# Attention b's score and value matmuls cut into quadrants of the array, their sums in two banks, and attention a's bias added by DMA

## The chip, the cores and the metric

One NeuronCore of one Trainium2 chip runs the whole program. The metric is device time in microseconds (us), from start to end of one execution; the number of a kernel is the median of its runs. The engines are named as in the profile: PE is TensorE (PEld its weight loads), DVE is VectorE, ACT is ScalarE, POOL is GpSimd, SP is SyncE, which here only issues DMAs.

## The reference, cut to what matters

```python
x = x + attn_a(layernorm(x), ...)        # 8 batches x 256 tokens x 128 features, 16 heads of 8
x = x + ffn(layernorm(x), ...)           # 8 experts, one for each token
x = x + attn_b(layernorm(x), W_K, W_Q, W_V, W_O)
x = x + ffn(layernorm(x), ...)

def attn_a(...):                          # ends in
    return out @ Wo.T + bo

def attn_b(x, W_K, W_Q, W_V, W_O):        # 16 heads of 64
    K, Q, V = projections of x            # biph
    scores = einsum('biph,biqh->biqp', K, Q)
    scores = where(tril, scores, NEG_INF) # query q sees keys p <= q
    attn = softmax(scores / sqrt(64))
    z = einsum('biph,biqp->biqh', V, attn)
    return einsum('bqf,df->bqd', z_flat, W_O)
```

Everything is float32. Attention b is causal: of the 256 keys, a query of the first 64 needs only the first 64.

## The kernel before, in words

The program is written in five instruction streams, one for each engine, with semaphores between them; the order in each stream is the order of the code. The stages are attention a (to about 91 us), the first feed-forward part with its sorting of tokens by expert (to about 180 us), attention b (to about 460 us) and the second feed-forward part. In attention b's last batches the routing of the second feed-forward part is woven in, by a table (`DUE`) that says after which step a piece of it is done.

Attention b runs over 8 batches with 4 steps each. A step (b, j), numbered n = 4b + j from -3 to 31, works on four heads, as two pairs x = 0 and x = 1, each pair on 128 partitions, one head in the rows 0 to 63 and the other in 64 to 127. Step n on PE does, in this order:

- S: `scores_b` of step n+1 for x = 0 and 1 (line 961). For each tile t of 128 queries and each head of the pair, one matmul with 64 rows and 128 columns: 128 keys are streamed for t = 0, 256 for t = 1. So 8 matmuls, into four PSUM banks (2x + head).
- T0: `turn_p` of step n, x = 0 (line 991): six transposes of the weights p, three for each head.
- J0: `project_qk` of step n+2, x = 0 (line 920): q and k of the pair, 2 matmuls over 256 tokens, into bank 4 (`jb`).
- V: `project_v` (line 927): a quarter of the values of a batch, one matmul of 512 columns into bank 7 (`bank[2]`).
- T1 and J1: the same as T0 and J0 for x = 1. J1 uses bank 4 again.
- for j = 0 also the output projection of the batch before (line 937, 16 matmuls), for j = 1 the transposes of the next batch's input (line 911).
- W: `values_b` of step n (line 1004): 8 matmuls with 128 rows (keys) and 64 columns (one head's values), 256 or 128 queries streamed, into bank 7.

DVE in step n: `copy_z` of step n-1 (line 1413, bank 7 into zT, 128x512), the reciprocal of the sums for x = 1 (line 1435), a wait for the whole of S (`scored`), four masked maxima of x = 0 (line 1426, in place in PSUM), `copy_qk` of J0 (line 1408), three maxima of x = 1, a copy of transposed weights (line 1417), the last maximum, the reciprocal of x = 0, for j = 1 the copy of the transposed input (line 1403), `copy_qk` of J1. What `DUE` adds comes behind that.

ACT in step n: two copies of transposed weights (line 658), exponentials with their sums for x = 0, head 0 (line 649, PSUM into SBUF), the copy of V (line 663), another copy of weights, the exponentials of head 1 and of x = 1, and then what `DUE` adds. POOL multiplies the exponentials by the reciprocals (line 512), two instructions for each x, and T0 and T1 wait for them.

Each matmul of float32 is two passes, two MATMUL records and two LDWEIGHTS in the profile, which stand one behind the other in the program. Semaphores that matter here: `b_s` (S done), `b_mx` (maxima), `b_qk` (qk copied), `b_j` (projected), `b_pv` (W done), `b_z` (zT written), `b_vp` (V done). V waits for `b_z` of the step before, since both use bank 7.

In attention a, eight rounds r of `out_a` (line 772) multiply the weighted values by Wo. Each pair of rounds shares a bank, and the first of a pair starts with a matmul of one row, 512 columns, that writes the bias (line 761); `residual_a` (line 1161, DVE) then adds the bank to xres. Between two rounds PE expands the attention weights (line 751), DVE multiplies them with the values (line 1146 and 1153), and POOL adds up the products (line 456).

## Time and profile before

| what | value |
|---|---|
| median of 3 runs | 532.01 us (531.11 to 533.39) |
| the profiled execution | 533.75 us, its span 532.0 us |
| mean granted TensorE clock | 0.926 of 2.4 GHz |
| PE, DVE, ACT, POOL busy over the span | 84%, 71%, 46%, 45% |
| attention b's steps in the steady part | 7.0 us (j = 2, 3), 7.2 (j = 1), 10.7 (j = 0) |

A line of the profile names the line of the code, the engine, the operation, what it writes and reads (`ps` is PSUM, `vT` holds the exponentials in attention b, `prod` holds zT, the transposed weights and the values), the shape and a count. In a timeline the first number is the start in us from the span's start, the second the time until the last of the merged records ended; records of the next group may overlap with it. A bracket gives the idle time of that engine just before and who ended it. Ends of matmuls are modelled, so their starts are the better measure.

### The profile page before, as it was taken

The numbers are of one execution on the slowest core, as the hardware profiler recorded it, in microseconds if no ns is written. First come the engines' busy times: TensorE is split into PE (matmuls) and PEld (weight loads), VectorE is DVE, ScalarE is ACT, GpSimd is POOL, SyncE is SP. The second block draws the span as 40 slices with busy tenths as digits, with TensorE's granted clock in tenths as the row PEclk, the third lists the DMA queues.
The fourth block names the chain that finished last, engine by engine and source line by source line (L and its number), as shares of the span: only waits on it lengthen the run. The fifth ranks groups of instructions, "written<-read, shape, count | busy, mean of one in ns | idle before, by whom it ended". The sixth has DMA issues, their size and how long they took to land.

```text
span 532.0 us, 10637 instructions
## 1 busy us (share of the span) xinstructions
PE 444.2 (84%) x3378; PEld 345.7 (65%) x3378; DVE 377.9 (71%) x1466; ACT 246.4 (46%) x867; POOL 237.4 (45%) x248
## 2 busy tenths in 40 slices
PE   2947897623999389999999999999999999539993
PEld 1324555522999256787777777777777687429992
DVE  6699987933666359857769688696888878446662
ACT  1631000501554036757747577476774847205550
POOL 6000987562444324534436335473354536513453
PEclk9988999555999789999999999999999999959997
DMA  8999900024664300000000000000000000136650
GB/s 314 401 423 421 377 2 1 29 93 119 210 180 133 88 2 2 0 1 2 1 1 3 1 1 12 10 21 2 2 11 12 20 1 22 41 96 198 178 156 6
DMA packets 21944, 47.80 MB, mean 90 GB/s; under 512 B 3297, under 2 KB 13544, under 8 KB 19458
## 3 DMA queue, kind: packets, MB, share of 16 engines
q1 hardware_dynamic: 18882, 40.80, 22.0%
q0 software_dynamic: 3008, 6.34, 3.5%
q8 instruction: 28, 0.46, 0.4%
q14 instruction: 26, 0.21, 0.2%
HBM read 23.88 MB, written 24.15 MB: 90 GB/s over the span
## 4 chain that ended last, share of the span: by engine, by line
PE 65%; DVE 11%; issue 8%; POOL 8%; DMA 3%; ACT 3%; POOLq 0%; SPq 0%; DVEq 0%
PE ps L920 9%; PE ps L864 8%; PE ps L877 7%; PE ps L991 7%; PE ps L961 7%; PE ps L1004 7%; PE ps L927 4%; PE ps L937 4%; POOL sorted_in L482 3%; POOL vT L512 3%; PE ps L751 2%; PE ps L709 2%; PE ps L772 2%; DVE prod L1102 2%; ACT vT L649 1%
## 5 line engine op out<-in xcount | busy, mean ns | idle before, releaser
L512 POOL TENSOR_TENSOR vT<-vT,prec 128x256 f32<-128x256 f32 (+1 forms) x128 | 103.2, 827 | 135.8 <-DVE prec L1435 135.3
L649 ACT ACTIVATE vT<-ps,nmax 128x128 f32<-128x128 f32 (+1 forms) x256 | 104.9, 437 | 13.4 <-DVE nmax L1426 11.7
L1426 DVE CUSTOM_DVE_ANT_0 ps<-ps,cst 128x128 f32<-128x128 f32 (+1 forms) x256 | 84.6, 383 | 10.2 <-PE ps L961 9.8
L658 ACT COPY prod<-ps 128x384 f32<-128x384 f32 x96 | 43.1, 483 | 74.2 <-PE ps L991 74.2
L920 PE MATMUL ps<-xnT,wb 128*128 128x256 f32 x256 | 67.4, 386 | 1.4 <-DVE qk L1408 0.9
L991 PEld LDWEIGHTS ps<-cst,vT 128*128 128x128 f32 x384 | 42.9, 141 | 31.0 <-issue 20.9
L991 PE MATMUL ps<-cst,vT 128*128 128x128 f32 x384 | 54.5, 278 | 3.2 <-POOL vT L512 3.2
L649 ACT ACTIVATION_READ_ACCUMULATOR vT<-ps,nmax 128x1 f32 x256 | 56.6, 221 | 0.0
L961 PE MATMUL ps<-qk 64*128 64x128 f32 (+1 forms) x512 | 51.3, 338 | 1.3 <-ACT vT L649 1.3
L1408 DVE COPY qk<-ps 128x512 f32<-128x512 f32 x64 | 43.4, 678 | 11.2 <-PE ps L920 11.2
L877 PE MATMUL ps<-w2s,pv 128*128 (+1 forms) x368 | 49.4, 277 | 1.0 <-ACT pv L622 0.5
L920 PEld LDWEIGHTS ps<-xnT,wb 128*128 128x128 f32 x256 | 44.5, 194 | 7.5 <-DVE qk L1408 2.4
L1004 PE MATMUL ps<-prod 128*64 128x256 f32 (+1 forms) x512 | 48.7, 332 | 0.1
L877 PEld LDWEIGHTS ps<-w2s,pv 128*128 128x128 f32 x368 | 44.7, 192 | 2.4 <-issue 2.0
L961 PEld LDWEIGHTS ps<-qk 64*128 64x128 f32 x512 | 35.6, 187 | 10.1 <-issue 5.6
L1004 PEld LDWEIGHTS ps<-prod 128*64 128x64 f32 x512 | 32.0, 136 | 15.3 <-issue 5.4
L482 POOL DMA_INDIRECT sorted_in<-pack,row x32 | 31.9, 996 | 17.7 <-issue 9.7
L456 POOL TENSOR_TENSOR sum<-pv 128x1024 f32<-128x1024 f32 x8 | 19.7, 2469 | 43.4 <-DVE pv L1146 42.9
L589 ACT ACTIVATE pack<-xres,shift,plus 128x128 f32<-128x128 f32 x32 | 13.5, 512 | 52.1 <-DVE root L1230 51.1
L489 POOL DMA_INDIRECT after_ffn<-pv,dest x23 | 22.9, 996 | 31.7 <-DVE pv L1341 22.7
L489 POOL DMA_INDIRECT out<-pv,dest x23 | 22.6, 982 | 30.9 <-DVE pv L1341 23.2
L1426 DVE DVE_READ_ACCUMULATOR2_ANT nmax<- 128x1 f32 x256 | 36.2, 142 | 0.0
(151 smaller groups left out, 806.9 us busy)
## 6 DMA issues: line engine op xcount, KB each, us to landing
sorted_in<-zero SPq DMA_DIRECT2D x1, 16512.0 KB, 58.7
pv<-in_w SPq DMA_DIRECT2D x30, 259.0 KB
pv<-sorted_in SPq DMA_DIRECT2D x46, 129.0 KB
wps<-in_w SPq DMA_DIRECT2D x1, 2072.0 KB, 8.7
w2s<-in_w SPq DMA_DIRECT2D x1, 2048.0 KB, 13.1
wb<-in_w_b SPq DMA_DIRECT2D x1, 1536.0 KB, 17.5
xres<-in_x SPq DMA_DIRECT2D x4, 256.0 KB, 4.0
b2s<-in_b SPq DMA_DIRECT2D x1, 512.0 KB, 14.4
```

The lines of the kernel that those rows point to most:

```text
L482: nc.gpsimd.indirect_dma_start(out=xs_dram, out_offset=bass.IndirectOffsetOnAxis(ap=row[:, t:t + 1], axis=0), in_=pack[:, t * ROW:(t + 1) ...
L489: nc.gpsimd.indirect_dma_start(out=place, out_offset=bass.IndirectOffsetOnAxis(ap=dest[q][:, 0:1], axis=0), in_=ys[q][:], in_offset=None, ...
L512: last = nc.gpsimd.tensor_tensor(px, px, view(prec, m_at(n, x) + t * 2, [[1, 2], [0, (t + 1) * P]]), ALU.mult)
L649: last = nc.scalar.activation(pb[:, o:o + (t + 1) * P], wide[:, c:c + (t + 1) * P], ACT.Exp, bias=nmax[:, m:m + 1], scale=-1.0, accum_out= ...
L658: nc.scalar.copy(pT[:, c:c + BLOCKS * P], bank[hh][:, 0:BLOCKS * P]).then_inc(b_pa, 1)
L877: last = nc.tensor.matmul(wide[:, s % 2 * 512:s % 2 * 512 + D], hT[s % 2][:, c * P:(c + 1) * P], w, start=c == 0, stop=c == FC - 1)
L920: last = nc.tensor.matmul(jb[:, i * L:(i + 1) * L], wb[:, c:c + P], xnT[:, 0:L], start=True, stop=True)
L961: last = nc.tensor.matmul(wide[:, c:c + (t + 1) * P], qk[rows, r + t * P:r + (t + 1) * P], qk[rows, r + L:r + L + (t + 1) * P], start=t == ...
L991: last = nc.tensor.transpose(bank[hh][:, c * P:(c + 1) * P], pb[:, o:o + P], ident)
L1004: last = nc.tensor.matmul(bank[2][hh * DHB:(hh + 1) * DHB, x * L + kt * P:(x + 1) * L], vb[:, v:v + DHB], pT[:, c:c + L - kt * P], start=k ...
L1408: nc.vector.tensor_copy(qk[:, r:r + 2 * L], jb).then_inc(b_qk, 1)
L1426: ins = nc.vector.tensor_tensor_reduce(out=s, in0=s, in1=cst[:, open_at:C_CAUSAL + P], scale=-1.0, scalar=-MASKED * 2, op0=ALU.add, op1=AL ...
```

## The change

- Attention b's scores: each matmul has 64 rows and 64 columns, a quadrant of the array. A tile's 128 queries are two halves, which stream only the keys that they may see. To give the two column halves equal work, the second tile's halves of 64 tokens are swapped: the tokens stand in the order 0, 1, 3, 2 (in blocks of 64), so the transposes of tile 1 write their halves swapped. For each pair 10 matmuls stand where 4 were, with 640 streamed columns for a head, 320 in each column half, where 384 were.
- The values: each matmul has 64 rows (half of a tile's keys) and 64 columns. The row half 0 adds up in bank 7, the row half 1 in bank 4. Sixteen matmuls in a step where 8 were, 320 streamed columns in a quadrant where 384 were.
- zT: ACT copies the first 64 queries of bank 7 and the other 192 of bank 4 (`copy_z`, at the head of its step; semaphore `b_za`), then DVE adds the 192 of bank 7 (`add_z`, `b_z`). DVE's add stands behind the four maxima of x = 0.
- J1 goes to bank 1 (`later`), a bank of the scores, in place of bank 4. So J0 waits for `b_za`, J1 for the maxima of x = 0, and S for both copies of its qk, where its first half waited for the first copy alone. DVE's second `copy_qk` stands ahead of the copy of the transposed input.
- The maxima write the masked, negated scores to SBUF, where the exponentials read them; S waits for the maxima and no longer for the exponentials.
- Attention a: the four bias matmuls go; POOL issues two DMAs that add the bias to xres, once all of xres has been normalized, and `residual_a` waits for them. The load of the bias row goes.

```diff
+QUERIES = ((0, 1), (3, 2))
+PLACES = QUERIES[0] + QUERIES[1]
+KEYS = (((0, 1),), ((0, 2),), ((0, 2), (3, 4)), ((0, 4),))
...
+            pool.wait_ge(a_xn, NU)
+            for t in range(T):
+                nc.gpsimd.dma_start(xres[:, t * NB * D:(t + 1) * NB * D], bass.AP(bo_a.tensor, 0, [[0, P], [1, NB * D]]),
+                                    accum_op=ALU.add).then_inc(in_bo, 16)
...
+            def copy_z(n):
+
+                act.wait_ge(b_pv, nth(n) + 1)
+                c = 2 * n[1] * L
+                nc.scalar.copy(view(prod, c, [[L, 2], [1, HALF]]), view(wide, 7 * 512, [[L, 2], [1, HALF]]))
+                nc.scalar.copy(view(prod, c + HALF, [[L, 2], [1, L - HALF]]),
+                               view(wide, 4 * 512 + HALF, [[L, 2], [1, L - HALF]])).then_inc(b_za, 1)
...
                 if k % 2 == 0:
                     need(pe, a_x, r // 2 - 1)
-                    nc.tensor.matmul(wide[:, o_bank(r):o_bank(r) + 512], view(cst, C_ID, [[0, P]], rows=1),
-                                     view(bo_r, 0, [[0, 4], [1, D]], rows=1), start=True, stop=False,
-                                     skip_group_check=True)
...
             def project_qk(n, x):
-                need(pe, b_qk, 2 * nth(n) + x)
+
+                if x == 0:
+                    if nth(n) > 2:
+                        pe.wait_ge(b_za, nth(n) - 2)
+                    else:
+                        need(pe, b_qk, 2 * nth(n) - 1)
+                else:
+                    need(pe, b_mx, 2 * nth(n) - 1)
+                    need(pe, b_qk, 2 * nth(n))
...
             def scores_b(n, x):
-                pe.wait_ge(b_qk, 2 * nth(n) + x + 1)
-                need(pe, b_e, 2 * nth(n) + x - 1)
+                pe.wait_ge(b_qk, 2 * nth(n) + 2)
+                need(pe, b_mx, 2 * nth(n) + x - 1)
                 r = (n[1] % 2 * 2 + x) * 2 * L
                 for t in range(T):
-                    for hh in range(2):
-                        rows = slice(hh * DHB, (hh + 1) * DHB)
-                        c = (2 * x + hh) * 512 + t * P
-                        last = nc.tensor.matmul(wide[:, c:c + (t + 1) * P], qk[rows, r + t * P:r + (t + 1) * P],
-                                                qk[rows, r + L:r + L + (t + 1) * P],
-                                                start=t == 0, stop=t == T - 1, skip_group_check=True)
+                    for half, q in enumerate(QUERIES[t]):
+                        for lo, hi in KEYS[q]:
+                            for hh in range(2):
+                                rows, at_q = slice(hh * DHB, (hh + 1) * DHB), r + (t * 2 + half) * HALF
+                                c = (2 * x + hh) * 512 + t * P
+                                last = nc.tensor.matmul(
+                                    wide[half * HALF:(half + 1) * HALF, c + lo * HALF:c + hi * HALF],
+                                    qk[rows, at_q:at_q + HALF], qk[rows, r + L + lo * HALF:r + L + hi * HALF],
+                                    start=t == 0, stop=t == T - 1, skip_group_check=True)
...
                 for x in range(2):
                     for kt in range(T):
-                        for hh in range(2):
-                            c = (2 * x + hh) * BLOCKS * P + kt * 2 * P
-                            v = (kt * HB + 2 * (2 * n[1] + x) + hh) * DHB
-                            last = nc.tensor.matmul(bank[2][hh * DHB:(hh + 1) * DHB, x * L + kt * P:(x + 1) * L],
-                                                    vb[:, v:v + DHB], pT[:, c:c + L - kt * P], start=kt == 0,
-                                                    stop=kt == T - 1, skip_group_check=True)
+                        for r, k in enumerate(QUERIES[kt]):
+                            rows, to = slice(r * HALF, (r + 1) * HALF), (bank[2], jb)[r]
+                            for hh in range(2):
+                                c = (2 * x + hh) * BLOCKS * P + kt * 2 * P + k % 2 * HALF
+                                v = (kt * HB + 2 * (2 * n[1] + x) + hh) * DHB
+                                last = nc.tensor.matmul(to[hh * DHB:(hh + 1) * DHB, x * L + k * HALF:(x + 1) * L],
+                                                        vb[rows, v:v + DHB], pT[rows, c:c + L - k * HALF], start=kt == 0,
+                                                        stop=kt == T - 1, skip_group_check=True)
...
-                s = wide[:, c:c + (t + 1) * P]
-                ins = nc.vector.tensor_tensor_reduce(out=s, in0=s, in1=cst[:, open_at:C_CAUSAL + P], scale=-1.0,
...
+                ins = nc.vector.tensor_tensor_reduce(out=pb[:, o:o + w], in0=wide[:, c:c + w],
+                                                     in1=cst[:, mask:mask + w], scale=-1.0,
...
+            def add_z(n):
+                dve.wait_ge(b_za, nth(n) + 1)
+                later_q = view(prod, 2 * n[1] * L + HALF, [[L, 2], [1, L - HALF]])
+                nc.vector.tensor_tensor(later_q, later_q, view(wide, 7 * 512 + HALF, [[L, 2], [1, L - HALF]]),
+                                        ALU.add).then_inc(b_z, 1)
```

How the instructions stand in an ordinary step (j = 2 of the first batch). PE before, from S to W: S is line 961, T0 and T1 are 991, J0 and J1 are 920, V is 927, W is 1004.

```order
L961 MATMUL ps<-qk 128x128 [waits b_e,b_qk]
L961 MATMUL ps<-qk 128x128
L961 MATMUL ps<-qk 128x256 x2
...
L920 MATMUL ps<-xnT,wb 128x256 [waits b_xTs,b_qk]
L920 MATMUL ps<-xnT,wb 128x256
L927 MATMUL ps<-wb,xnT 128x512 [waits b_v,b_z]
...
L1004 MATMUL ps<-prod 64x256 [waits b_v,b_z,b_pd,b_pa]
L1004 MATMUL ps<-prod 64x256
L1004 MATMUL ps<-prod 64x128 x2
```

PE after, the same step: S is line 995, J0 is 950, V is 958, W is 1044.

```order
L995 MATMUL ps<-qk 64x64 [waits b_mx,b_qk]
L995 MATMUL ps<-qk 64x64
L995 MATMUL ps<-qk 64x128 x2
L995 MATMUL ps<-qk 64x256 x2
L995 MATMUL ps<-qk 64x128 x2
L995 MATMUL ps<-qk 64x64 x2
...
L950 MATMUL ps<-xnT,wb 128x256 [waits b_xTs,b_za]
L950 MATMUL ps<-xnT,wb 128x256
L958 MATMUL ps<-wb,xnT 128x512 [waits b_v,b_z]
...
L1044 MATMUL ps<-prod 64x256 [waits b_z,b_v,b_qk,b_pd,b_pa]
```

The order of the pieces is the same; the matmuls of S and W are more and smaller, and V still waits for `b_z`, which another instruction now raises.

DVE before, from the copy of zT to the first `copy_qk` (line 1426 is a maximum and the read of its accumulator).

```order
L1413 COPY prod<-ps 128x512 [waits b_pv]
L1435 RECIPROCAL prec<-psum 128x4 [waits b_e]
L1426 ISA ps,nmax<-ps,cst 128x128 [waits b_s]
...
L1426 ISA ps,nmax<-ps,cst 128x256
L1426 ISA nmax 128x1
L1408 COPY qk<-ps 128x512 [waits b_j]
```

DVE after (1469 is the maximum, 1479 the reciprocal, 1449 `copy_qk`, 1454 `add_z`).

```order
L1479 RECIPROCAL prec<-psum 128x4 [waits b_e]
L1469 ISA vT,nmax<-ps,cst 128x128 [waits b_s]
...
L1469 ISA vT,nmax<-ps,cst 128x256
L1469 ISA nmax 128x1
L1454 TENSOR_TENSOR prod<-prod,ps 128x2x192 [waits b_za]
L1449 COPY qk<-ps 128x512 [waits b_j]
```

What raises `b_z` moved from the head of the step, ahead of the wait for S, to behind the four maxima, which wait for S.

## Rows read from the trace of the kernel before

**Rows 1.** Busy us of PE, PEld, DVE, ACT, POOL, and clock, in a stretch.
```profile
213.00:284.00 71.00, 71.00 (x558) 54.07 (x556) 53.25 (x224) 46.38 (x182) 29.89 (x38) 1.00 0.01 1
```
**Rows 2.** Timeline of PE in step 6, an ordinary one.
```profile
245.41 1.58 PE L961 MATMUL ps<-qk 64*128 64x128 f32 x16
246.92 0.87 PE L991 MATMUL ps<-cst,vT 128*128 128x128 f32 x6
...
248.49 1.02 PE L927 MATMUL ps<-wb,xnT 128*128 128x512 f32 x2
249.35 0.82 PE L991 MATMUL ps<-cst,vT 128*128 128x128 f32 x6
...
250.97 1.52 PE L1004 MATMUL ps<-prod 128*64 128x256 f32 x16
252.42 0.38 PE L961 MATMUL ps<-qk 64*128 64x128 f32 x2
```
**Rows 3.** Timeline of DVE in the same step.
```profile
247.03 0.30 DVE L1426 CUSTOM_DVE_ANT_0 ps<-ps,cst 128x128 f32<-128x128 f32 x1 [0.74 <-PE ps L961]
...
248.26 0.14 DVE L1426 DVE_READ_ACCUMULATOR2_ANT nmax<- 128x1 f32 x1
248.69 0.69 DVE L1408 COPY qk<-ps 128x512 f32<-128x512 f32 x1 [0.29 <-PE ps L920]
...
251.37 0.18 DVE L1435 RECIPROCAL prec<-psum 128x4 f32<-128x4 f32 x1 [0.21 <-ACT vT L649]
251.46 0.66 DVE L1408 COPY qk<-ps 128x512 f32<-128x512 f32 x1
```
**Rows 4.** Timeline of ACT in the same step.
```profile
249.55 0.59 ACT L663 COPY prod<-ps 128x512 f32<-128x512 f32 x1 [0.20 <-PE ps L927]
```
**Rows 5.** Timeline of PE in a stretch of 0.1 us: attention a's scores, four column tiles.
```profile
26.72 0.42 PE L722 MATMUL ps<-prod,sel 128*32 128x256 f32 x4
```
**Rows 6.** Timeline of PE in 0.1 us: head of step 6, two row tiles.
```profile
245.41 0.38 PE L961 MATMUL ps<-qk 64*128 64x128 f32 x2
```
**Rows 7.** Groups by form: busy us, mean ns of one, for DVE and ACT.
```profile
L1426 DVE CUSTOM_DVE_ANT_0 ps<-ps,cst 128x256 f32<-128x256 f32 x128 | 58.3, 455 | 0.0
L1153 DVE TENSOR_TENSOR pv<-ps,vsum 128x256 f32<-128x256 f32 x8 | 3.3, 412 | 0.0
L1161 DVE TENSOR_TENSOR xres<-xres,ps 128x512 f32<-128x512 f32 x4 | 2.7, 680 | 0.1
L649 ACT ACTIVATE vT<-ps,nmax 128x256 f32<-128x256 f32 x128 | 62.8, 491 | 0.0
L658 ACT COPY prod<-ps 128x384 f32<-128x384 f32 x96 | 43.1, 483 | 74.2 <-PE ps L991 74.2
L559 ACT ACTIVATE vT<-vT 128x256 f32<-128x256 f32 x8 | 3.2, 404 | 0.0
```
**Rows 8.** Attention a: a bias in the chain of waits, then DVE's timeline.
```profile
69.08 1.05 PE ps L761 x2
...
61.43 0.29 DVE L1130 SCALAR_TENSOR_TENSOR zall<-ex,ps 128x128 f32<-128x128 f32 x1 [1.13 <-PE ps L734]
...
72.77 2.48 DVE L1146 TENSOR_TENSOR pv<-ps,vT 128x512 f32<-128x512 f32 x4 [1.42 <-PE ps L751]
...
82.03 2.48 DVE L1146 TENSOR_TENSOR pv<-ps,vT 128x512 f32<-128x512 f32 x4 [2.23 <-PE ps L751]
```
**Rows 9.** Timeline of DVE (steps 12, 31) and ACT (step 27), late or at the end.
```profile
293.42 0.68 DVE L1413 COPY prod<-ps 128x512 f32<-128x512 f32 x1
...
418.76 1.71 ACT L589 ACTIVATE pack<-xres,shift,plus 128x128 f32<-128x128 f32 x4
...
457.71 0.69 DVE L1413 COPY prod<-ps 128x512 f32<-128x512 f32 x1 [0.56 <-PE ps L1004]
```
**Rows 10.** DMA issues: KB, us to landing.
```profile
sorted_in<-zero SPq DMA_DIRECT2D x1, 16512.0 KB, 58.7
```
**Rows 11.** Timeline of PE at the end of attention b (step 30).
```profile
446.60 2.02 PE L947 MATMUL ps<-wob,prod 128*128 128x128 f32 x16
```

More of the change, by code:

```diff
@@ L98, in constants @@
     c[:, C_BEFORE:C_BEFORE + P] = r[:, None] < r[None]
-    c[:, C_CAUSAL:C_CAUSAL + P] = np.where(r[None] > r[:, None], MASKED, 0.0)
+    k = np.arange(L)
+    k = HALF * np.array(PLACES)[k // HALF] + k % HALF
+    for t, at, n in ((0, C_CAUSAL, P), (1, C_LATE, L)):
+        q = HALF * np.array(QUERIES[t])[r // HALF] + r % HALF
+        c[:, at:at + n] = np.where(k[None, :n] > q[:, None], MASKED, 0.0)
     c[:, C_FIRST:C_FIRST + NE] = NE - np.arange(NE)
@@ L689, in _ @@
             all_steps(step, 3, 0)
+            copy_z(at(0, LAST))
             residual(1, NGB - 1)
@@ L919, in project_qk @@
                     c = i * HB * DHB + (2 * n[1] + x) * P
-                    last = nc.tensor.matmul(jb[:, i * L:(i + 1) * L], wb[:, c:c + P], xnT[:, 0:L], start=True, stop=True)
+                    last = nc.tensor.matmul((jb, later)[x][:, i * L:(i + 1) * L], wb[:, c:c + P], xnT[:, 0:L],
+                                            start=True, stop=True)
                 last.then_inc(b_j, 1)
@@ L990, in turn_p @@
                         o = p_at(n, x, hh, c)
-                        last = nc.tensor.transpose(bank[hh][:, c * P:(c + 1) * P], pb[:, o:o + P], ident)
+                        to = bank[hh][:, 0:P] if c == 0 else view(wide, (5 + hh) * 512 + c * P + HALF, late)
+                        last = nc.tensor.transpose(to, pb[:, o:o + P], ident)
                     last.then_inc(b_t, 1)
```

57 lines of the change are left out of this document (31 added, 26 removed).

## The prediction

> **What bounds the kernel now.** I read the stages first: in attention b's steady part PE is busy for 71.00 of 71 us at the full clock, DVE for 53.25, ACT for 46.38 [rows 1]. Then the chain of waits, of which each whole period there is PE's S and W, and then the timeline of one ordinary step, step 6, which the others repeat to 0.02 us. PE goes through it without a gap: S starts at 245.41, T0 at 246.92, V at 248.49, T1 at 249.35, W at 250.97, the next S at 252.42 [rows 2]. So a step is 7.01 us, S takes 1.51 and W 1.45 of it. PE is the bound, but the reader is to see how close three loops run beside it. DVE can begin its maxima only 1.62 us after S begins (247.03), is through with four of them at 248.40 (248.26 + 0.14), idles 0.29 us and starts `copy_qk` at 248.69; its last `copy_qk` ends at 252.12, 0.30 us ahead of the next S [rows 3]. ACT copies V at 249.55, 1.06 us after V began [rows 4], and its exponentials end 0.21 us after DVE wanted them. A change that frees 0.6 us on PE meets these at once.
>
> **Do quadrants run side by side?** V streams 512 columns in two passes in 0.86 us (249.35 - 248.49): 1.68 ns a column for both. S before has 384 columns for a pair, each streamed for two heads: if the heads ran one behind the other it would be 4 x 384 x 1.68 = 2.58 us, side by side 1.29. It takes 1.51 with its ends [rows 2], so side by side, and two records start within the same hundredth [rows 6]. In attention a four column tiles of 32 start within 0.1 us, four records of 256 columns [rows 5], although the second pass of the first matmul stands ahead of the first pass of the second in the program. I take it that four quadrants do the same. Then S streams 2 x 320 x 1.68 = 1.075 us, 0.215 less than 1.29, and W the same 0.215 less.
>
> The Trainium skill (TensorE: Matmul & The Clock Gate, The mechanism) says that matmuls start and end in strict program order; by that rule the halves of a tile, which are not interleaved pass by pass, would wait for one another and S would stream 640 ns a pair, as before. [Rows 5] speak against the rule. It is rival 1.
>
> **Ends of S and W.** Between streams lie a weight load and a drain: S is 1.51 - 1.29 = 0.22 longer than its stream, W 1.45 - 1.29 = 0.16. Weights of 64 columns instead of 128 load in half the time in S (estimate: 0.05 less), and W and the next S have the same tiling after the change, so up to a further 0.1 goes. I take 0.15 for both together (bounds 0 and 0.22).
>
> **If nothing waited,** a step would be 7.01 - 0.43 - 0.15 = 6.43. It does not come to that:
>
> **V waits for add_z.** V needs bank 7 free. Before, the copy of zT stood at the head of DVE's step and was through long before V. Now DVE reaches `add_z` only behind the wait for S and four maxima. From the next S = 0: S takes 1.25 (1.51 - 0.215 - 0.05), maxima start at 1.36 (0.11 later, as 247.03 - 246.92), four take 1.32 (247.03 to where the next could start, about 248.35), `add_z` 384 elements a partition, between 0.41 for 256 and 0.68 for 512 [rows 7], so 0.55: ends at 3.23. Behind it V's weight load can't be fetched ahead, so about 0.17 for semaphore and load (0.06 is what other waits of PE take, 0.11 a weight load of 128 columns, which is the start of S above its drain). V streams from 3.40, where it streamed from 3.08: **0.32 later**, though S is shorter. Queued behind V on PE are T1, J1, W and the next S. `add_z` itself waits for ACT's `copy_z`, two copies at the head of ACT's step: ACT is free about 0.5 us into the step and they are 0.25 and 0.48 (the latter as a copy of 384 [rows 7]), through at 1.4, so hidden behind the maxima.
>
> **Two paths from V.** PE: T1, J1, W and S' took 252.42 - 248.49 = 3.93; less 0.215 and 0.15 is 3.57, so 6.97. The other is new, S' waits for both `copy_qk`: V to the copy of V 1.06, on to the reciprocal 1.82 (251.37 - 249.55), `copy_qk` 0.09 + 0.66, semaphore 0.06: 3.40 + 3.69 = 7.09. In this path two exponentials now read SBUF: the nearest row with SBUF in and an accumulator is 404 ns for 256 against 491 [rows 7], so 0.14 less for a head: 6.95. On the same ground the maxima write SBUF: a plain PSUM to SBUF operation of 256 takes 412, a maximum in place 455 [rows 7]; what of the 43 ns is the write and what the accumulator the trace does not say. I take 0.02 each, four in each path: 0.08. Both paths then give **6.88, 0.13 less** than 7.01. Bounds: 7.1 (no gain in ends or maxima) and 6.7 (all 0.22 of the ends, 43 ns a maximum).
>
> The skill (VectorE: DVE Perf Modes, The TRN2 errata) gives ScalarE 224 fixed cycles with an SBUF source against 172 with PSUM, by which each exponential would be 43 ns slower, an estimate; the sum would have 0.09 us more in the second path and 0.23 more than mine, 7.1 a step. The trace disagrees: 404 against 491.
>
> **The sum over attention b.** Ordinary steps are 23 (n = 2 to 11, 13 to 19, 21 to 24, 28 and 29); in those with j = 0 the 3.7 us of output projection lie behind V as well and change nothing. 23 x 0.13 = -3.0. In steps 1, 12, 20, 25 and 26 DVE comes late, with work of the routing ahead of the copy of zT (step 12: 293.42, 2 us into the step [rows 9]), the maxima start at 2.1 or later, and V, which had not waited, goes to 4.1: T1, which had waited for POOL until 4.5, now starts at 5.0. That is +0.5 less the saved 0.37, and some: +0.2 each, +1.0. In step 27 ACT is busy with routing until 420.4 [rows 9], 2.1 us into the step; `copy_z` and with it J0 wait: +0.3. At the end the projection of step 30 (446.60 [rows 11]) now needs bank 0 and waits for maxima that are through at about 447.2: +0.6; and after the last W the chain is ACT 0.73, semaphore, `add_z` 0.55 where it was one copy of 0.69 (457.71 [rows 9]): +0.55 with W's gain taken off. Attention b: -3.0 + 1.0 + 0.3 + 1.15 = **-0.55**.
>
> **Attention a.** Four bias matmuls of 1.05 us go, three of them in the chain of waits. Behind each of the three DVE idles for PE, 1.13, 1.42 and 2.23 us [rows 8], each longer than 1.05, so each gives its whole time: 3 x 1.05 = **-3.15**. The fourth lies beside DVE's statistics for the next stage, which don't wait for it, and is hidden: 0. POOL's two DMAs stand ahead of its sums, which start 30 us later, and are needed at 64; they run beside the zero fill (58.7 us to landing [rows 10]). Cost 0; if they queued behind the fill they would land at 67 to 70 and cost 2 to 4. Later stages shift as a whole; the clock can step up elsewhere in the first feed-forward part, +-1.
>
> **Sum.** The profiled execution took 533.75; -3.15 - 0.55 = -3.7 gives 530.05. It is 1.74 above the median of 532.01, so the time I predict is **528.3**.
>
> **Rivals.** 1. *The quadrants don't run side by side* (strict order, or an array that can't take twice the instructions: 40 passes of S in 1.07 us). S and W stay at 1.29 and V comes 0.215 later still: 3.62 + 3.93 - 0.15 = 7.40 for PE's path, 7.3 less the maxima, +0.3 in 31 steps = +9.3, with attention a -3.15 and the late steps +2.5: 533.75 + 8.6 - 1.74 = **540.6**, slower. It decides from the point where S takes over 1.45. For it: no row shows tiles cut both ways, or unequal neighbours. Against: [rows 5, 6]. Chance 0.13. 2. *DVE is quicker than I price it*: writes to SBUF save all of 43 ns or more, `add_z` takes 0.45, all ends go. V comes at 3.1, a step at about 6.65: 31 x -0.36 = -11, so 533.75 - 3.15 - 11 + 2.4 - 1.74 = **520.3**. Chance 0.18. 3. *The bias by DMA gives nothing*, since it lands late: **531.4**. Chance 0.07. The forecast has 0.62.
>
> **Numbers.** About 0.5% (2.7 us) is what a measurement here can tell from no change: below 529.35 is faster, above 534.7 slower. The forecast's own spread (bounds of a step, 6.7 to 7.1 over 23 steps, rarely at their ends) is 524.5 to 532.5; it is faster 0.37, same 0.24, slower 0.01. Rival 2 is faster, 3 the same, 1 slower. Together 0.55, 0.31, 0.14. The range leaves out rival 1 and the lower half of rival 2: 519 to 534.5.
>
> **What would show it.** Right: S about 1.25 us from its first matmul to T0, V with an idle PE of about 0.5 us ahead of it, released by DVE's add; steps of 6.9; PE no longer at 100%. No PE record at the bias, DVE's three waits shorter by 1 us. Wrong: S over 1.45 (rival 1); no wait at V or steps under 6.7 (rival 2); DVE waiting for a DMA at the first `residual_a` (rival 3); or the next S waiting long for the second `copy_qk`, which would make the second path the bound.

## The result, and the profile after

The changed kernel took **535.68 us** (median of 7 executions, 534.18 to 536.77), the kernel before 532.01 (531.11 to 533.39): ratio 1.0055, 95% interval 1.0034 to 1.0077. That is slower by 2.9 us by the ratio (3.7 by the medians), where 528.3 was predicted and the range ended at 534.5.

The two profiled executions took 534.18 and 533.75, a difference of only 0.43: that of after is the fastest of its seven executions, that of before is slower than all seven timed ones of its kernel. So the traces can't be subtracted as wholes; each stage has to be set beside a second profile. Distances between the same instructions (read from the traces, us; a round of weighted values begins with DVE's multiplication; V is step 0's or 29's first V matmul):

| stretch | before | before, 2nd profile | after | after, 2nd profile |
|---|---|---|---|---|
| attention a, first to eighth round of weighted values (DVE) | 31.93 | 31.94 | 31.48 | 29.84 |
| first to last dispatch of the first feed-forward part | 21.29 | 19.38 | 19.30 | 19.33 |
| attention b, V of step 0 to V of step 29 | 238.52 | 238.52 | 236.74 | 236.72 |
| from there to the first transpose of the last feed-forward part | 35.76 | 35.60 | 40.22 | 40.31 |
| last feed-forward part | 56.23 | 56.27 | 56.68 | 56.66 |

The body of attention b gained 1.8, its end lost 4.5 to 4.7, the last part 0.4, and attention a gained 0.5 or 2.1. The first profile of before had lost 1.9 us in the dispatches, which the second did not, so it is no property of the kernel.

The same stretch of attention b as [rows 1]: PE has gaps now, DVE is less busy, ACT more.

```profile
213.00:284.00 71.00, 69.32 (x917) 55.19 (x915) 49.31 (x223) 54.27 (x202) 30.95 (x39) 1.00 0.01 2
```

PE's timeline of step 6, which answers to [rows 2]: S is L995, T0 and T1 L1027, J0 and J1 L950, V L958, W L1044.

```profile
242.32 1.28 PE L995 MATMUL ps<-qk 64*64 64x64 f32 x40
243.53 0.87 PE L1027 MATMUL ps<-cst,vT 128*128 128x128 f32 x6
244.24 1.03 PE L950 MATMUL ps<-xnT,wb 128*128 128x256 f32 x4
245.42 1.12 PE L958 MATMUL ps<-wb,xnT 128*128 128x512 f32 x2 [0.15 <-DVE prod L1454]
246.38 0.82 PE L1027 MATMUL ps<-cst,vT 128*128 128x128 f32 x6
247.04 1.03 PE L950 MATMUL ps<-xnT,wb 128*128 128x256 f32 x4
248.00 1.32 PE L1044 MATMUL ps<-prod 64*64 64x256 f32 x32
249.27 1.10 PE L995 MATMUL ps<-qk 64*64 64x64 f32 x29
```

S takes 1.21 us to T0 where it took 1.51 (1.27 in the next step, where it starts behind a wait), and V waits for DVE's add. DVE in the same step, as [rows 3]; L1454 is `add_z`, L1449 `copy_qk`:

```profile
243.70 0.29 DVE L1469 CUSTOM_DVE_ANT_0 vT<-ps,cst 128x128 f32<-128x128 f32 x1 [0.35 <-PE ps L995]
...
244.82 0.55 DVE L1454 TENSOR_TENSOR prod<-prod,ps 128x384 f32<-128x384 f32 x1
...
248.46 0.18 DVE L1479 RECIPROCAL prec<-psum 128x4 f32<-128x4 f32 x1 [0.32 <-ACT vT L662]
248.56 0.66 DVE L1449 COPY qk<-ps 128x512 f32<-128x512 f32 x1
```

`add_z` ends at about 245.4 (244.82 + 0.55) and V's first record is at 245.42, 3.10 us after S (3.08 before). The last `copy_qk` ends at 249.22 and the next S starts at 249.27: that wait is now the end of the step too, and the step is 6.95; the next one is 7.00, since V comes 3.15 after its S.

At the end of the stage stands the loss. PE's timeline of steps 30 and 31; L979 is the last output projection, [rows 11] before:

```profile
438.24 1.32 PE L1044 MATMUL ps<-prod 64*64 64x256 f32 x32
439.38 1.28 PE L995 MATMUL ps<-qk 64*64 64x64 f32 x40
440.59 0.88 PE L1027 MATMUL ps<-cst,vT 128*128 128x128 f32 x6
443.30 3.45 PE L979 MATMUL ps<-wob,prod 128*128 128x128 f32 x16 [1.83 <-DVE prod L1454]
446.54 1.07 PE L1027 MATMUL ps<-cst,vT 128*128 128x128 f32 x6
...
450.84 0.85 PE L1027 MATMUL ps<-cst,vT 128*128 128x128 f32 x6 [1.22 <-ACT vTt L610]
452.74 1.13 PE L979 MATMUL ps<-wob,prod 128*128 128x128 f32 x8 [1.05 <-DVE prod L1454]
```

PE idles 1.83 us ahead of the first projection, and its 16 matmuls then take 3.45 us; before it idled nowhere there and they took 2.02. What the projection waited for is DVE's `add_z` of step 29, which stands behind the four maxima and ends at about 443.2:

```profile
442.61 0.55 DVE L1454 TENSOR_TENSOR prod<-prod,ps 128x384 f32<-128x384 f32 x1
```

Busy times in the stretch of the slow matmuls (columns as in [rows 1]; the column after POOL's is the granted clock) say why they are slow: half, the 1.2 GHz level.

```profile
443.60:447.00 3.40, 3.40 (x19) 3.40 (x18) 0.32 (x4) 0.11 (x2) 1.86 (x2) 0.50 0.22 78
```

### The profile page after: what moved, and what is told of

Read it like the earlier page. It is cut to its first block, busy times and chain, and to the rows that moved or that the text cites. A ratio compares the mean times of both kernels' runs of the same rounds, so it can differ in the third digit from the quotient of the medians.

```text
span 532.3 us, 13274 instructions
## 1 busy us (share of the span) xinstructions
PE 432.3 (81%) x4650; PEld 351.7 (66%) x4650; DVE 364.4 (68%) x1466; ACT 272.8 (51%) x931; POOL 239.0 (45%) x250
## 4 chain that ended last, share of the span: by engine, by line
PE 57%; DVE 26%; ACT 6%; issue 5%; DMA 3%; POOL 2%; SPq 0%; POOLq 0%; DVEq 0%; ACTq 0%
PE ps L885 8%; PE ps L898 8%; PE ps L958 7%; DVE vT L1469 6%; PE ps L968 5%; PE ps L995 5%; PE ps L1044 4%; PE ps L950 4%; PE ps L775 3%; ACT vT L662 3%; DVE prod L1454 3%; PE ps L1027 3%; PE ps L733 2%; PE ps L793 2%; DVE pack L1275 2%
## 5 line engine op out<-in xcount | busy, mean ns | idle before, releaser
L662 ACT ACTIVATE vT<-vT,nmax 128x128 f32<-128x128 f32 (+1 forms) x256 | 113.4, 449 | 8.9 <-DVE nmax L1469 8.7
L1469 DVE CUSTOM_DVE_ANT_0 vT<-ps,cst 128x128 f32<-128x128 f32 (+1 forms) x256 | 77.8, 351 | 11.9 <-PE ps L995 11.7
L950 PE MATMUL ps<-xnT,wb 128*128 128x256 f32 x256 | 67.2, 386 | 1.6 <-ACT prod L678 1.1
L1027 PEld LDWEIGHTS ps<-cst,vT 128*128 128x128 f32 x384 | 43.7, 141 | 19.3 <-issue 15.8
L1027 PE MATMUL ps<-cst,vT 128*128 128x128 f32 x384 | 54.4, 278 | 1.2 <-ACT vTt L610 1.2
L662 ACT ACTIVATION_READ_ACCUMULATOR vT<-vT,nmax 128x1 f32 x256 | 49.2, 192 | 0.0
L950 PEld LDWEIGHTS ps<-xnT,wb 128*128 128x128 f32 x256 | 44.3, 193 | 7.2 <-ACT prod L678 1.4
L898 PEld LDWEIGHTS ps<-w2s,pv 128*128 128x128 f32 x368 | 45.9, 196 | 1.5 <-issue 1.5
L1449 DVE COPY qk<-ps 128x512 f32<-128x512 f32 x64 | 43.2, 675 | 4.9 <-PE ps L950 4.9
L995 PE MATMUL ps<-qk 64*64 64x64 f32 (+2 forms) x1280 | 41.6, 272 | 2.8 <-DVE qk L1449 2.8
L958 PE MATMUL ps<-wb,xnT 128*128 128x512 f32 x64 | 36.3, 649 | 8.7 <-DVE prod L1454 7.6
L1044 PE MATMUL ps<-prod 64*64 64x256 f32 (+3 forms) x1024 | 42.2, 303 | 0.1
L995 PEld LDWEIGHTS ps<-qk 64*64 64x64 f32 x1280 | 39.0, 134 | 4.7 <-DVE qk L1449 3.6
L1044 PEld LDWEIGHTS ps<-prod 64*64 64x64 f32 x1024 | 36.2, 133 | 7.8 <-issue 5.4
L502 POOL DMA_INDIRECT out<-pv,dest x23 | 22.6, 983 | 31.1 <-DVE pv L1382 30.3
## 6 DMA issues: line engine op xcount, KB each, us to landing
xres<-in_bo_a POOLq DMA_DIRECT2D x2, 512.0 KB, 13.1
```

Source lines behind the costliest of these rows:

```text
L502: nc.gpsimd.indirect_dma_start(out=place, out_offset=bass.IndirectOffsetOnAxis(ap=dest[q][:, 0:1], axis=0), in_=ys[q][:], in_offset=None, ...
L662: last = nc.scalar.activation(px, px, ACT.Exp, bias=nmax[:, m:m + 1], scale=-1.0, accum_out=psum[:, m:m + 1])
L898: last = nc.tensor.matmul(wide[:, s % 2 * 512:s % 2 * 512 + D], hT[s % 2][:, c * P:(c + 1) * P], w, start=c == 0, stop=c == FC - 1)
L950: last = nc.tensor.matmul((jb, later)[x][:, i * L:(i + 1) * L], wb[:, c:c + P], xnT[:, 0:L], start=True, stop=True)
L958: nc.tensor.matmul(bank[2][:], xnT[:, i % 2 * P:(i % 2 + 1) * P], wb[:, c:c + 512], start=True, stop=True).then_inc(b_vp, 1)
L995: last = nc.tensor.matmul(wide[half * HALF:(half + 1) * HALF, c + lo * HALF:c + hi * HALF], qk[rows, at_q:at_q + HALF], qk[rows, r + L + l ...
```

## The experiments

Ratios are to the kernel before, runs of the same chip side by side, with the 95% interval.

**1. a_only.** The kernel before with the diff's bias by DMA alone (POOL's two accumulating DMAs, `residual_a`'s wait, no bias matmul).

```
             def out_a(r):
-                    nc.tensor.matmul(wide[:, o_bank(r):o_bank(r) + 512], view(cst, C_ID, [[0, P]], rows=1),
...
+            pool.wait_ge(a_xn, NU)
+            for t in range(T):
+                nc.gpsimd.dma_start(xres[:, t * NB * D:(t + 1) * NB * D], bass.AP(bo_a.tensor, 0, [[0, P], [1, NB * D]]),
+                                    accum_op=ALU.add).then_inc(in_bo, 16)
```

> The kernel before with only attention a's bias by DMA. Theory A (what the two traces show: the microsecond of each bias matmul is gone, but the first loads land 0.35 us later, DVE's multiplication of the weights then lies beside POOL's sums and takes 3.3 us where it took 2.2, and PE, idle longer, falls to the 1.2 GHz level for some 3 us at 68): no gain, 531.5 to 533.5, ratio 0.999 to 1.003. Rival: the bias by DMA pays its 3.15 us as predicted and attention b loses more than it seems: 529, ratio 0.994.

530.70 us, ratio 0.9973 (0.9954 to 0.9992). Neither is right: it pays, but some 1.4 us (0.4 to 2.4 by the interval) instead of 3.15. Its profile shows both sides of it: DVE's multiplication takes the 3.3 us, but PE, after the same idle stretch as in the kernel after, keeps its clock, and the stretch of attention a takes 29.84, 2.1 less than before. In the same profile the last feed-forward part is 0.8 us longer than before (see "What no term had" below). PE in this kernel, and then in the kernel after:

```profile
66.91 2.76 PE L754 MATMUL ps<-ex,sel 64*128 64x512 f32 x12 [2.32 <-DVE pv L1146]
```
```profile
66.89 4.09 PE L775 MATMUL ps<-ex,sel 64*128 64x512 f32 x12 [2.32 <-DVE pv L1186]
```

**2. b_only.** The kernel after with the four bias matmuls and the load of `bo_r` back, no DMA by POOL.

```
             def out_a(r):
+                    nc.tensor.matmul(wide[:, o_bank(r):o_bank(r) + 512], view(cst, C_ID, [[0, P]], rows=1),
...
-            pool.wait_ge(a_xn, NU)
-            for t in range(T):
...
             def residual_a(u):
-                dve.wait_ge(in_bo, T * 16)
```

> The kernel after with attention a's bias matmuls put back, so attention b's part alone. Theory A: its steps give back about 3 us over the stage, its end costs 4 to 4.5 us more than before, feed-forward 0.4: 533.5 to 534.5, ratio 1.003 to 1.005. Rival: the DMA part saves 3.15 and this part costs 6.8: 538.5, ratio 1.012.

535.73 us, ratio 1.0062 (1.0039 to 1.0085). The rival is out, and the theory's 1.003 to 1.005 somewhat low: attention b costs 3.3 us by itself, with 236.71 for V to V and 40.32 for the end. With a_only that makes 1.9, and 2.9 was measured for both, inside the intervals. PE idles ahead of the first projection here too, and the clock is at the 1.2 GHz level from 445.4 to 448.8.

**3. tail_whole.** The last three steps keep the old form of the values: matmuls of `values_b` and `copy_z` on DVE as before from step 29 on. The last output projection sums in bank 4 again and so doesn't wait for the maxima.

```
+WHOLE = 29
...
             def out_proj_last(lo, hi):
                 pe.wait_ge(b_qk, 2 * NB * STEPS)
-                pe.wait_ge(b_mx, 2 * LAST + 1)
...
-                        last = nc.tensor.matmul(wide[:, t * P:(t + 1) * P],
+                        last = nc.tensor.matmul(jb[:, t * P:(t + 1) * P],
...
             def values_b(n):
+                if nth(n) >= WHOLE:
+                    for x in range(2):
+                        for kt in range(T):
...
             def step(b, j):
+                if ok(at(b, j - 1)) and nth(n) > WHOLE:
+                    copy_z(at(b, j - 1))
...
-                if ok(at(b, j - 1)):
+                if ok(at(b, j - 1)) and nth(n) <= WHOLE:
                     add_z(at(b, j - 1))
```

> The kernel after, but the values of the last three steps (29, 30, 31) are again computed with tiles of 128 rows into bank 7 and copied by DVE at the head of its step, and the last output projection sums in bank 4 again. Theory E (the end of attention b loses since its first projection waits 1.8 us for add_z and the maxima, PE's clock falls to 1.2 GHz for 3.4 us there, and ACT's copies queue behind routing): 2.5 to 4 us less than the kernel after, so 531.5 to 533, and the trace has no level of 1.2 GHz at 443. Rival (the end is late by add_z's own length and the narrower distance of the last steps, whatever the first projection does): at most 1 us less, 534.5 or more.

530.62 us, ratio 0.9963 (0.9945 to 0.9980): by the ratios 4.9 us less than the kernel after, more than expected, and now faster than before. 4.3 of it lie in the end of attention b (table below). The projection waits 0.43 us, and there is no low level:

```profile
441.50 0.88 PE L1028 MATMUL ps<-cst,vT 128*128 128x128 f32 x6
442.80 2.02 PE L980 MATMUL ps<-wob,prod 128*128 128x128 f32 x16 [0.43 <-DVE prod L1466]
444.66 0.82 PE L1028 MATMUL ps<-cst,vT 128*128 128x128 f32 x6
```

**4. tail_fill.** The kernel after, with PE kept busy in that wait.

```
             def out_proj_last(lo, hi):
                 pe.wait_ge(b_qk, 2 * NB * STEPS)
+                if lo == 0:
+                    pe.wait_ge(b_za, LAST - 1)
+                    for i in range(4):
+                        nc.tensor.matmul(jb[:, 0:L], wb[:, 0:P], xnT[:, 0:L], start=True, stop=True)
```

> The kernel after with four matmuls of no use (128x256, into bank 4) in the 1.8 us in which PE waits ahead of the first last projection of step 30. Theory C (PE's clock falls because of that idle stretch, and the 16 matmuls behind it take 3.45 us instead of 2.02 and T1 0.25 more): no level of 1.2 GHz near 443, PE's distance from the projection to the next W back from 5.0 to 3.4, and 1.6 us less than the kernel after: ratio 1.002 to 1.004. Rival (the level comes from elsewhere, or the wait moves on): 1.005 to 1.007.

534.50 us, ratio 1.0043 (1.0013 to 1.0072). At the place it does what theory C says: the projection still starts 5.06 us after W, but takes 2.02 again.

```profile
441.91 1.89 PE L978 MATMUL ps<-xnT,wb 128*128 128x256 f32 x8
443.91 2.02 PE L983 MATMUL ps<-wob,prod 128*128 128x128 f32 x16
445.77 0.82 PE L1031 MATMUL ps<-cst,vT 128*128 128x128 f32 x6
```

But the 1.64 us did not all arrive. In this profile the clock then fell at 452.2 and stayed low until 482.9, where in the kernel after it fell at 460.7, and the last W to W took 8.76 us instead of 7.51. Its executions spread over 531.1 to 538.4, more than any other kernel's; the interval does not separate it from the kernel after.

The end in pieces, starts from PE's timelines (P is the first projection of L979 or its like):

| from, to | before | after | tail_whole | tail_fill |
|---|---|---|---|---|
| W of step 29, P | 3.96 | 5.06 | 4.01 | 5.06 |
| P, W of step 30 | 3.38 | 5.01 | 3.38 | 3.37 |
| W of 30, W of 31 | 6.17 | 7.51 | 6.26 | 8.76 |
| W of 31, last projection | 2.39 | 2.76 | 2.39 | 3.85 |
| sum | 15.90 | 20.34 | 16.04 | 21.04 |

So the 4.4 us are 1.1 of wait, 1.6 of clock, 1.3 in step 31 and 0.4 in the last chain. Of the 1.3, 1.2 are the wait at 452.74 in the rows above: the projection starts 1.90 behind T0 (450.84), where it started 0.69 behind it. `add_z` of step 30 waits for ACT's `copy_z` (two copies), and that stands behind ACT's residual of the routing:

```profile
450.60 0.88 ACT L602 ACTIVATE pack<-xres,shift,plus 128x128 f32<-128x128 f32 x2
451.38 0.25 ACT L677 COPY prod<-ps 128x128 f32<-128x128 f32 x1
...
452.04 0.56 DVE L1454 TENSOR_TENSOR prod<-prod,ps 128x384 f32<-128x384 f32 x1 [1.38 <-ACT prod L678]
```

No run took that queue away alone; tail_whole removes it with the rest.

**5. scores_only.** Scores in quadrants, values as before, bias matmuls back. The maxima still write to SBUF, J1 still goes to bank 1, and S still waits for both copies of q and k.

```
-WHOLE = 29
+WHOLE = 0
...
             def project_qk(n, x):
                 if x == 0:
-                    if nth(n) > 2:
-                        pe.wait_ge(b_za, nth(n) - 2)
-                    else:
-                        need(pe, b_qk, 2 * nth(n) - 1)
+                    need(pe, b_qk, 2 * nth(n) - 1)
```

The lines are set against tail_whole.

> Only the scores in quadrants (and their maxima to SBUF): values in tiles of 128 rows into bank 7, copied by DVE at the head of its step as in the kernel before, bias matmuls put back. Theory V (in the kernel after each step's V waits for add_z, which takes away most of what the quadrants of the scores give): here V waits for nothing, a step is 7.01 less 0.22 to 0.27 = 6.74 to 6.79, which gives 6 to 8 us over attention b: 524 to 526.5, ratio 0.986 to 0.990. Rival (the wait for DVE's second copy of q and k before the next S is as late as V's, so that it takes over): steps of 6.85 to 6.9, 528 to 530, ratio 0.992 to 0.997.

527.04 us, ratio 0.9893 (0.9871 to 0.9915). A step is 6.77 and PE goes through without a gap; V follows J0 at 2.84 from S:

```profile
244.26 1.33 PE L993 MATMUL ps<-qk 64*64 64x64 f32 x40
245.53 0.88 PE L1025 MATMUL ps<-cst,vT 128*128 128x128 f32 x6
246.24 1.03 PE L949 MATMUL ps<-xnT,wb 128*128 128x256 f32 x4
247.10 1.02 PE L957 MATMUL ps<-wb,xnT 128*128 128x512 f32 x2
```

So this part of the change is worth 5.6 us. That is the quadrants of the scores together with the maxima in SBUF and the new bank; no run has them apart.

**6. values_only.** Values in quadrants, scores in tiles of 128 rows, bias matmuls back.

```
             def scores_b(n, x):
...
-                    for half, q in enumerate(QUERIES[t]):
-                        for lo, hi in KEYS[q]:
...
+                    for hh in range(2):
+                        rows = slice(hh * DHB, (hh + 1) * DHB)
+                        c = (2 * x + hh) * 512 + t * P
+                        last = nc.tensor.matmul(wide[:, c:c + (t + 1) * P], qk[rows, r + t * P:r + (t + 1) * P],
```

> The kernel after with the scores in two tiles of 128 query rows as before, and the bias matmuls put back: the values alone in quadrants, with copy_z on ACT and add_z on DVE. Theory V (V waits for add_z, and with S at 1.51 again that wait ends 0.26 later): the step is 7.25 to 7.35, so 7 to 9 us more over attention b, and the late end of the stage as in the kernel after: 541 to 545, ratio 1.017 to 1.025. Rival (add_z is not what sets the step; a shorter W gives its 0.2): steps of 6.8 to 6.9, 533 to 535.

541.51 us, ratio 1.0162 (1.0125 to 1.0199), 0.1% below the expected ratios, which the interval includes. A step is 7.20 and V comes 3.35 us after S:

```profile
252.27 1.58 PE L993 MATMUL ps<-qk 64*128 64x128 f32 x16
253.78 0.87 PE L1024 MATMUL ps<-cst,vT 128*128 128x128 f32 x6
254.49 1.03 PE L950 MATMUL ps<-xnT,wb 128*128 128x256 f32 x4
255.62 0.70 PE L958 MATMUL ps<-wb,xnT 128*128 128x512 f32 x1
```

W is shorter by 0.2 and the step longer by 0.2: what ends V's wait decides, not what PE has to do. The ratio is worth 8.6 us; less the 5.7 of scores_only that is 2.9, near the 3.3 of b_only, which has both. At the end of the stage PE idled 1.43 us ahead of the first projection and its 16 matmuls took 2.02, so the clock did not fall there.

**7. no_add.** tail_whole without `add_z`; ACT's second copy raises `b_z`.

```
             def copy_z(n):
...
-                               view(wide, 4 * 512 + HALF, [[L, 2], [1, L - HALF]])).then_inc(b_za, 1)
+                               view(wide, 4 * 512 + HALF, [[L, 2], [1, L - HALF]])).then_inc(b_z, 1)
...
             def step(b, j):
-                if ok(at(b, j - 1)) and nth(n) <= WHOLE:
-                    add_z(at(b, j - 1))
```

> tail_whole without add_z: in steps 0 to 28 the second bank's sums are copied and the first bank's are never added to them (this leaves out a part of the computation: the keys of the first and fourth blocks for the later queries). Theory V: V follows J0 at about 2.95 from S, and the step falls from 7.0 to between 6.5 and 6.75, which is 7 to 13 us less than tail_whole's 530.6: 518 to 524, ratio 0.972 to 0.983. Rival (the chain from V over ACT and DVE's second copy to the next S, or DVE as a whole, holds the step at 6.9 anyway): 528 or more, ratio over 0.991.

518.89 us, ratio 0.9726 (0.9685 to 0.9767). The step is 6.59, V 2.78 us after S. So the wait for the add and its 0.55 us on DVE cost 0.4 us in an ordinary step and 13 us over the stage (223.58 from V to V, against 236.67). The step still ends in the wait for `copy_qk` (it ends at 248.06, S starts at 248.12): W to S is 1.27 here too, where it is 1.15 without a wait.

**8. add_late.** A try to have both: the add off V's path. W waits as V does here, and DVE calls `add_z` behind `copy_qk(n2, 1)`, but for j = 0.

```
             def copy_z(n):
-                nc.scalar.copy(view(prod, c, [[L, 2], [1, HALF]]), view(wide, 7 * 512, [[L, 2], [1, HALF]]))
-                nc.scalar.copy(view(prod, c + HALF, [[L, 2], [1, L - HALF]]),
+                need(act, b_z, nth(n) - 1)
+                nc.scalar.copy(prod[:, c:c + 2 * L], bank[2][:])
+                nc.scalar.copy(view(sum4, n[1] % 2 * 2 * L + HALF, [[L, 2], [1, L - HALF]]),
                                view(wide, 4 * 512 + HALF, [[L, 2], [1, L - HALF]])).then_inc(b_za, 1)
...
             def project_v(n, b, i):
-                need(pe, b_z, nth(n))
+                need(pe, b_za if nth(n) <= WHOLE else b_z, nth(n))
```

> tail_whole, but ACT copies both banks of the values to SBUF (bank 7 whole, bank 4's 384 columns into a buffer of their own), V waits for these copies alone, and DVE's add_z, now with both operands in SBUF, stands at the end of its step (in every fourth step, ahead of the output projection, where it was). Theory V (the wait for add_z is what keeps a step at 7.0): the step falls to that of no_add, 6.6, at full results: 519 to 522, ratio 0.973 to 0.982. Rival (ACT's 0.34 us more per step, or the add's wait for POOL's SBUF operations ahead of the next maxima, takes over): step 6.75 to 6.9, 525 to 530.

527.40 us, ratio 0.9922 (0.9899 to 0.9944): the rival. V does follow J0 at once (249.50), but T0 now starts 1.43 us after S, where no_add and the kernel after have 1.26 or 1.27 in such a step:

```profile
246.49 1.33 PE L997 MATMUL ps<-qk 64*64 64x64 f32 x40
247.92 0.88 PE L1029 MATMUL ps<-cst,vT 128*128 128x128 f32 x6
```

T0 needs POOL's normalized rows. POOL's four operations took 3.50 us instead of 3.36 beside the add (246.36 to 246.97), which now has two operands in SBUF, and they begin behind DVE's reciprocal as ever: the second of them took 1.35 instead of 1.04, it ended at 247.86, and T0 starts at 247.92. A step is 6.62 or 6.75, and some later ones lose more, those with routing work on DVE among them (7.70 against 6.77 in scores_only from V of step 10 to V of step 11; 234.14 over the stage, 1.2 more than scores_only). The cause of these stays open.

**9. scores_bias.** scores_only and a_only together.

> Scores in quadrants with values as in the kernel before (as scores_only), and attention a's bias by DMA (as a_only). Theory: the two parts add up, ratio 0.989 of the one and 0.997 of the other: 0.986, 524.5 to 526. Rival (the bias by DMA gives nothing where PE then idles and its clock falls, so its part is luck of the run): 527, ratio 0.989 to 0.991.

525.42 us, ratio 0.9864 (0.9829 to 0.9898). The parts add up. With number 10 it is the best version that computes everything, by the medians 6.7 us under the kernel before; no_add is faster but leaves out a part of the sums.

**10. fill_first.** scores_bias with a useless matmul of 1.05 us at the first bias's place.

```
                 if k % 2 == 0:
                     need(pe, a_x, r // 2 - 1)
+                    if r == 0:
+                        nc.tensor.matmul(wide[:, o_bank(r):o_bank(r) + 512], ident, ex[:, 0:512], start=True,
+                                         stop=True)
```

> scores_bias with a matmul of no use (1.05 us, as the bias matmul was) back at the first of the four places. Theory P (behind the first place DVE's multiplication by 1/z, which starts earlier without the matmul, is held until POOL's sum of 1024 ends, so it ends when POOL lets it and the microsecond is worth nothing): 525.4 again within 0.7, DVE's multiplication starts 0.5 us later, ends at the same distance from POOL's sum and takes 2.2 instead of 3.3. Rival (it is worth its 1.05 us): 526.5, and the multiplication ends a microsecond later.

525.21 us, ratio 0.9879 (0.9853 to 0.9905). By the medians that is 0.2 less than scores_bias, by the ratios 0.8 more, so the times alone can't tell no cost from a microsecond. The traces can. DVE's multiplication by 1/z, first in the kernel after and then here, with POOL's operation that lies under it:

```profile
62.24 3.30 DVE L1174 TENSOR_TENSOR ex<-ex,zinv 128x1280 f32<-128x1280 f32 x1
```
```profile
61.85 2.35 POOL L469 TENSOR_TENSOR sum<-pv 128x1024 f32<-128x1024 f32 x1
64.28 2.40 POOL L473 TENSOR_TENSOR sum<-sum 128x512 f32<-128x512 f32 x1
```
```profile
62.72 2.45 DVE L1186 TENSOR_TENSOR ex<-ex,zinv 128x1280 f32<-128x1280 f32 x1
```
```profile
61.47 2.34 POOL L470 TENSOR_TENSOR sum<-pv 128x1024 f32<-128x1024 f32 x1
63.89 2.40 POOL L474 TENSOR_TENSOR sum<-sum 128x512 f32<-128x512 f32 x1
```

POOL's sum ends at 64.20 and 63.81, DVE's multiplication at 65.54 and 65.17: 1.34 and 1.36 after it (1.35 in the profile of before). Whenever DVE starts, it gets through only once POOL is done. The next sum of POOL, 1.27 elsewhere, is 2.40 for the same reason the other way round. Against scores_bias the multiplication starts 0.86 us later after the first round and takes 0.85 less (0.5 and 1.1 were expected), and the stretch of the table's first row takes 29.85 us in both. So the first microsecond was worth nothing.

**11. after_again.** No edit.

> The kernel after, unchanged, to see what its profile shows a second time: ratio 1.003 to 1.008; the level of 1.2 GHz near 443 again and PE's wait of 1.8 us there; the one at 68 may be elsewhere or absent, as it was in four of the six profiles of kernels with the bias by DMA.

535.44 us, ratio 1.0055 (1.0037 to 1.0073), the same as in the first comparison. The low level was there at 443.9 and absent at 68.

**12. before_again.** No edit, one execution.

> The kernel before, unchanged, to see what its profile shows a second time: theory (its first profile lost 1.9 us between the first and the last dispatch of the first feed-forward part, 21.3 us where eight other kernels with the same instructions there take 19.3): 19.3 us there, and a time of 531 to 532.5. Rival (it is a property of the kernel before): 21.3 again.

530.97 us, 19.38 in the dispatches. Its other rows in the table agree with the first profile of before to 0.2 us; between the last dispatch and the last output of that feed-forward part, which the table doesn't have, it took 51.84 us instead of 53.19.

## Why the prediction was wrong, point by point

- **Quadrants side by side: right.** S takes 1.21 to 1.27 (predicted 1.25). W to S is 1.15 where S waits for nothing (the step before the one shown; 1.45 before). The Trainium skill (TensorE: Matmul & The Clock Gate, The mechanism) says that matmuls start and end in strict program order; by that S would have kept 1.5, and rival 1 given 540.6. The trace disagrees for tiles of different rows and columns: a pass of each of the four quadrants starts within 0.02 us of 242.32, and the second pass of the first, which stands ahead of the other three in the program, at 242.38.
- **V waits for add_z: right, and it decides the step.** V starts 3.10 after S, where 3.40 less the 0.08 of the maxima was put in, so 0.22 earlier. The four maxima took 1.12 (243.70 to 244.82), where 1.24 was put in, and V starts 0.05 behind `add_z`, not 0.17. But its first record then lasts 0.10 longer than one that did not wait, which comes back in the next term.
- **The path from V to the next S: mis-sized, and it takes back what V won.** It is the second path, through ACT and the last `copy_qk`, that ends the step, in 3.85 (245.42 to 249.27) where 3.69 - 0.14 = 3.55 was put in. 0.10 of the 0.30 is V's longer record: the copy of V starts 1.16 behind it, not 1.06. The other 0.20 is the failed term, "so 0.14 less for a head", the exponentials from SBUF, taken from a row of another stage [rows 7]: from the copy of V to the reciprocal it was 1.88, where 1.82 - 0.14 was put in. The groups by form of ACT show the opposite of a saving (busy us, mean ns of one):

```profile
L662 ACT ACTIVATE vT<-vT,nmax 128x256 f32<-128x256 f32 x128 | 63.8, 498 | 0.0
L662 ACT ACTIVATE vT<-vT,nmax 128x128 f32<-128x128 f32 x128 | 51.2, 400 | 8.9 <-DVE nmax L1469 8.7
```

  They were 491 and 384, and from start to start a pair with its accumulator grew from 0.80 to 0.89, 0.04 to 0.05 each. The Trainium skill's figures (VectorE: DVE Perf Modes, The TRN2 errata), 52 cycles more with an SBUF source, an estimate of 43 ns, were the better guide, and the trace agrees with them. The prediction had set them aside for one row of another function (an identity with an accumulator, but without a bias).
- **The step: 6.88 predicted, 6.95 to 7.00 measured; the body -1.7 predicted, -1.8 measured, which is luck.** From V to V, the ordinary steps of the kind that was priced went from 7.03 to 7.00: 0.03 each and not 0.13. Where the output projection or the transposes of the input lie between two V, most went from 10.70 to 10.51 and from 7.23 to 7.04: 0.19, since the next S there waits for nothing. That they would give more than the others was not seen. In steps 1, 12 and 20 V came 0.8 to 1.0 us later, but nearly all of it was made good in the next step; steps 25 and 26 cost 0.3 and 0.5, step 27 nothing. Together with the steps that made it good these gave +0.65, where +1.3 less 0.4 was put in.
- **The end of attention b is the step that failed most: +1.15 predicted, +4.5 to 4.7 measured.** "The projection of step 30 now needs bank 0 and waits for maxima" was seen, but sized at 0.6 instead of 1.1: `add_z` of step 29, which stands behind these maxima and takes 0.55, was left out there; that an idle PE would drop to 1.2 GHz and do the next 16 matmuls at half speed (1.6) was not considered; and the last `copy_z` was followed only in the last chain (0.55, 0.4 measured), not in step 31, where it queues behind ACT's routing (1.3). tail_whole gave nearly all of it back (16.04 against 15.90 before), and with that the kernel is faster than before.
- **Attention a is the second: -3.15 predicted, some -1.4 by the ratio, -2.1 in the profiles without a low level.** "Each gives its whole time" holds for the second and third matmul alone; the first only made DVE wait for PE where it would have waited for POOL. In three of nine profiles with the bias by DMA the clock also fell for 3.4 us at 67 to 68, and the stretch then took 31.2 to 31.5 instead of 29.84. In a fourth, tail_fill, it fell at 52.8 (31.1), as it did at 52.8 and 53.2 in b_only and values_only, which have the bias matmuls; so it is not the DMA alone that brings such a fall. In the profile of after, where it fell, and of a_only, where it did not, PE had idled the same 2.32 us ahead of 66.9, so what tips it stays open. That the DMA itself is hidden was right: 13.1 us to landing, and no wait for it.
- **What the sum was made against.** Taking off 1.74 for the profiled execution was right: beside the second profile it had 1.9 us more in the dispatches and 1.35 more behind them.
- **What no term had:** the last feed-forward part is 0.4 longer. It begins at the 1.2 GHz level, and the clock rose 5.6 us after its first transpose, at 481.2, instead of 4.8 us, at 480.4. All fourteen profiles go the same way, to 0.1 us. From that transpose to the end of the span it took 55.7 and 55.8 us in scores_only and scores_bias, where the clock rose after 3.8 and 3.5 us, 56.3 in before, 56.7 in after, and 57.1 in a_only and tail_whole, where it rose after 6.4. So a_only's 2.1 us in attention a and 0.8 lost here make about its 1.4 by the ratio. What sets the moment of the rise stays open.
- **The sum of it.** With a body of -1.8, an end of +4.6, a last part of +0.4, and attention a at -0.5 or -2.1, the two profiles of after stand at +2.7 and +1.1; the ratio gave +2.9 (1.8 to 4.1). Against the forecast of -3.7 the end is 3.4 us off, attention a 1.1 or 2.7 and the last part 0.4. A rest of some 0.2 to 1.8 us has no cause assigned.

## What to carry to other kernels

A change that shortens an engine's work should be followed not only through the ordinary step but through the last ones, where its waits meet other work: here the body gained 1.8 us and the end lost over twice that. When an edit joins two parts with one output, price each alone; the scores in quadrants gave 5.6 us, and the values in quadrants, which need an add in the middle of the step, took more than that back. An agreement of totals is no proof of the terms: steps that gained 0.03 and steps that gained 0.19 gave 0.12 on the mean, near the predicted 0.13. Before removing a wait for one engine, ask what the waiting instruction would have met next: a DVE operation with both operands in SBUF may be held by POOL whatever PE does.

## What the runs showed of the hardware

- DVE and POOL excluded each other: DVE's 1280-element multiplication with both operands in SBUF took 2.24, 2.45 or 3.30 us by when it started, and always ended 1.34 to 1.36 us after POOL's sum; POOL's 512-element sum took 2.40 under it and 1.27 elsewhere. The Trainium skill (SBUF — State Buffer, Who interferes with whom) says that a DVE instruction with two SBUF inputs contends with a GpSimd instruction that reads SBUF, and the trace agrees; looked up beforehand it would have removed one of the three microseconds from the prediction.
- An idle stretch of 1.8 us on PE was followed by 3.4 us at the 1.2 GHz level in both profiles of the kernel after and in b_only; filled with useless matmuls it was not, but a longer low stretch then came earlier (452.2 instead of 460.7). Holding the clock at one place did not hold it. In values_only PE idled 1.43 us at that place and kept its clock; it fell for 3.4 us at 459.4 instead, behind waits of 1.22 and 1.05 us that the kernel after has too (450.84, 452.74) without a fall. So the length of the idle stretch just ahead does not decide it alone.
- Maxima written to SBUF instead of PSUM: four in 1.12 us instead of 1.23, the read of the accumulator 0.08 instead of 0.14.
